# Attention kernel: the row of score maxima turned by VectorE and moved by DMA, its steps placed earlier

## The chip, the core and the metric

One core of a Trainium2 chip. The metric is the device time of one execution in microseconds (us); lower is better. TensorE multiplies matrices into PSUM, VectorE and ScalarE work on PSUM and SBUF, GpSimd on SBUF alone, and SyncE (SP) and ScalarE issue the DMA transfers, each into a queue of its own.

## The reference, cut to what matters

Eight batches of 256 queries attend to 1601 keys in 16 heads, and a feed-forward stage on one row per batch and a gate follow. The change is in the attention.

```python
x = x + xattn(layernorm(x), ctx)          # x (8, 256, 256), ctx (8, 1601, 64)
q_r = einsum(q_big, W_qr)                 # queries of 16 heads, 64 wide
k_r = einsum(kv_rope, W_kr)
scores = einsum('bhsr,bhlr->bhsl', q_r, k_r)
attn = softmax(scores, axis=-1)           # the maximum of a row of scores is taken off first
ctx_c = einsum('bhsl,bld->bhsd', attn, kv_rope)
```

## The kernel before

Everything is one program with an instruction stream for each engine; the order of each is written out by hand, and semaphores join them. The work goes by batch (8), by pair of heads (8 a batch, 64 in all, numbered `g`) and by step (13 a pair, `t` from 0 to 12, one for each tile of 128 keys; the last tile has 65). A pair holds 512 columns: two heads of 256 queries.

In each step TensorE makes the scores of one tile of keys for pair `p`, transposed (keys in the partitions, queries in the columns), by two matmuls into `ps_s` (L747, L748). The second carries the small parts of the operands, and one row of it, row 64 of `qq`, holds minus the maximum of each query, so that the scores come out shifted. ScalarE takes the exponential (L473). GpSimd, or VectorE at steps 2 and 9, makes the low part of the probabilities (`make_low`, L210), and six steps later (`LAG`) TensorE multiplies the probabilities with the keys (`p_kv`, L666, L669, L676).

The maxima are found one pair ahead. In each step TensorE makes one tile of scores of a later pair, untransposed (queries in the partitions), in one of three banks of `ps_m` (`maxima`, L620; the thirteenth, short one is L623), and VectorE reduces it (`read_maxima`, L942). `EARLY` (3) says how many of the 13 are made in the pair before the last one: steps 0 to 9 of pair `p` make numbers 3 to 12 for `p + 1`, and steps 10 to 12 make numbers 0 to 2 for `p + 2`. At step 10 VectorE reduces the 16 partial maxima of a query to one, negated, in `negm` (`negate_max`, L950). At step 11 TensorE turns its four columns into a row by four matmuls with the identity (`max_row`, L631) into `ps_x`, and ScalarE copies that row, divided by 16, into row 64 of the next pair's `qq` (`copy_row`, L386). The scores of step 0 of the next pair wait for this copy (`mrow_copied`).

The bank `ps_x` is shared by the queries, the turned keys, the context that is turned back, the row of maxima and the parts of the projection behind the attention. TensorE waits in `take_x` until the previous user is done with it. The queries for pair `p + 2` are made at step 3 (`queries`, L608). ScalarE rounds them (`high_part`, L386) in the same step and moves them at step 4 by two transfers (`move_high`); VectorE makes their low part at step 4 (`low_part`, L931); and SP moves both parts by four transfers (`move_queries`), which wait for each part in turn. The first maxima of a pair wait for all six transfers.

The projection behind the attention of the batch before ends in `ps_x` at step 0 of pair 2 (L692), and VectorE reads it there (`post_a`, L979). Pairs 4 to 6 hold the rest of that stage. Ahead of the first pair lies a lead-in with the folded weights, the first queries and the first row; SP then issues 17 loads for later stages ahead of the first batch's transfers.

## Time and profile before

| | |
|---|---|
| median of 3 runs | 1149.35 us (1148.54 to 1155.92) |
| the profiled execution | 1147.16 us, its span 1145.4 us |
| TensorE busy | 1067.0 us (93%) |
| VectorE busy | 883.4 us (77%) |
| GpSimd busy | 889.1 us (78%) |
| ScalarE busy | 656.4 us (57%) |
| mean granted clock of TensorE | 0.963 of full speed |

The span runs from the first to the last instruction; the profiled execution's own time has 1.8 us more around it. Busy shares are of the span. Matmuls overlap, so that TensorE's busy time says that work was under way, not that it ran at its peak.

### The profile page before, as it was taken

The numbers are of one execution on the slowest core, as the hardware profiler recorded it, in microseconds if no ns is written. First come the engines' busy times: TensorE is split into PE (matmuls) and PEld (weight loads), VectorE is DVE, ScalarE is ACT, GpSimd is POOL, SyncE is SP. The second block draws the span as 40 slices with busy tenths as digits, with TensorE's granted clock in tenths as the row PEclk, the third lists the DMA queues.
The fourth block names the chain that finished last, engine by engine and source line by source line (L and its number), as shares of the span: only waits on it lengthen the run. The fifth ranks groups of instructions, "written<-read, shape, count | busy, mean of one in ns | idle before, by whom it ended". The sixth has DMA issues, their size and how long they took to land.

```text
span 1145.4 us, 35018 instructions
## 1 busy us (share of the span) xinstructions
PE 1067.0 (93%) x14644; PEld 713.7 (62%) x14644; DVE 883.4 (77%) x1573; ACT 656.4 (57%) x1179; POOL 889.1 (78%) x956
## 2 busy tenths in 40 slices
PE   5789999999999999999999999999999999999361
PEld 4436666766666666666676666666666666667240
DVE  5488888687877888778868887788878787887448
ACT  1546666566655756565656665566656665666322
POOL 0339988799888978898879988797889886877713
PEclk9989999999999999999999999999999999999555
DMA  9120001000100001000100010000100020000002
GB/s 339 58 77 16 21 19 30 13 17 18 30 16 15 24 15 29 11 20 19 30 12 18 18 30 16 16 20 17 30 12 21 19 89 10 14 16 2 1 2 74
DMA packets 42526, 35.93 MB, mean 31 GB/s; under 512 B 7864, under 2 KB 39416, under 8 KB 41920
## 3 DMA queue, kind: packets, MB, share of 16 engines
q1 hardware_dynamic: 31552, 25.29, 7.4%
q10 hardware_dynamic: 10816, 8.40, 2.4%
q8 instruction: 116, 1.90, 0.7%
q14 instruction: 42, 0.34, 0.1%
HBM read 17.27 MB, written 2.10 MB: 17 GB/s over the span
## 4 chain that ended last, share of the span: by engine, by line
PE 86%; DVE 8%; issue 2%; ACT 2%; DMA 1%; POOL 1%; ACTq 1%; SPq 0%; DVEq 0%; POOLq 0%
PE ps_s L748 15%; PE ps_s L747 15%; PE ps_m L620 14%; PE ps_o L666 9%; PE ps_o L669 8%; PE ps_o L676 8%; PE ps_x L608 3%; PE ps_x L692 3%; DVE mx L942 2%; PE ps_x L631 2%; PE ps_x L684 1%; PE ps_x L719 1%; DMA plo_all<-wqr_dram 1%; PE ps_s L564 1%; PE ps_s L565 1%
## 5 line engine op out<-in xcount | busy, mean ns | idle before, releaser
L210 POOL TENSOR_TENSOR plo_all<-big 128x512 f16<-128x512 f32 x640 | 688.2, 1094 | 170.2 <-ACT big L473 168.9
L942 DVE TENSOR_REDUCE mx<-ps_m 128x1 f32<-128x512 f32 (+1 forms) x832 | 545.4, 666 | 183.5 <-PE ps_m L620 153.1
L473 ACT ACTIVATE big<-ps_s 128x512 f32<-128x512 f32 x768 | 457.1, 597 | 336.4 <-PE ps_s L748 329.4
L748 PE MATMUL ps_s<-qq,k_hx 96*128 96x512 f16 (+1 forms) x832 | 317.8, 382 | 0.0
L747 PE MATMUL ps_s<-qq,k_hl 128*128 128x512 f16 (+1 forms) x832 | 316.2, 380 | 1.4 <-ACT big L473 1.4
L620 PE MATMUL ps_m<-k_hl,qq 128*128 128x512 f16 x768 | 292.2, 381 | 4.5 <-ACT k_hl L386 3.5
L666 PEld LDWEIGHTS ps_o<-k,big 128*128 128x128 bf16 x3072 | 185.6, 97 | 122.7
L669 PE MATMUL ps_o<-k,big 128*128 128x64 f16 x3072 | 219.5, 193 | 0.0
L676 PE MATMUL ps_o<-k,plo_all 128*128 128x65 f16 x3072 | 218.3, 193 | 0.0
L666 PE MATMUL ps_o<-k,big 128*128 128x65 f16 x3072 | 217.5, 193 | 0.0
L210 DVE TENSOR_TENSOR plo_all<-big 128x512 f16<-128x512 f32 x128 | 168.1, 1314 | 0.0
L669 PEld LDWEIGHTS ps_o<-k,big 128*128 128x128 bf16 x3072 | 146.2, 98 | 0.0
L676 PEld LDWEIGHTS ps_o<-k,plo_all 128*128 128x128 f16 x3072 | 144.6, 97 | 0.1
L620 PEld LDWEIGHTS ps_m<-k_hl,qq 128*128 128x128 f16 x768 | 76.2, 99 | 100.6 <-DVE mx L942 7.3
L747 PEld LDWEIGHTS ps_s<-qq,k_hl 128*128 128x128 f16 (+1 forms) x832 | 81.5, 98 | 3.4 <-ACT big L473 2.0
L748 PEld LDWEIGHTS ps_s<-qq,k_hx 96*128 96x128 f16 (+1 forms) x832 | 82.4, 99 | 0.8 <-issue 0.5
L319 POOL TENSOR_TENSOR tables<-tables 128x256 f32<-128x256 f32 (+3 forms) x64 | 55.1, 860 | 26.9 <-DMA tables<-kv_last_dram 26.3
L210 POOL TENSOR_TENSOR plo_last<-pr_last 65x512 f16<-65x512 f32 x64 | 66.7, 1043 | 0.0
L608 PE MATMUL ps_x<-xnt,mw 128*128 128x256 f16 x384 | 52.2, 272 | 2.4 <-DVE mw L921 1.4
L608 PEld LDWEIGHTS ps_x<-xnt,mw 128*128 128x128 f16 x384 | 37.1, 97 | 20.9 <-DVE mw L921 1.6
L473 ACT ACTIVATE pr_last<-ps_s 65x512 f32<-65x512 f32 x64 | 37.9, 593 | 14.5 <-PE ps_s L748 14.5
L386 ACT ACTIVATE qq<-ps_x 1x512 f16<-1x512 f32 x64 | 37.6, 587 | 5.7 <-PE ps_x L631 4.1
(189 smaller groups left out, 914.2 us busy)
## 6 DMA issues: line engine op xcount, KB each, us to landing
qq<-q_hi SPq DMA_DIRECT2D x128, 32.0 KB, 1.9
qq<-q_hi ACTq DMA_DIRECT2D x128, 32.0 KB, 1.9
qq<-q_lo SPq DMA_DIRECT2D x128, 32.0 KB, 1.8
tables<-kv_dram SPq DMA_DIRECT2D x8, 384.0 KB
big<-wq_dram ACTq DMA_DIRECT2D x1, 2048.0 KB, 14.8
xs<-x_dram SPq DMA_DIRECT2D x4, 512.0 KB, 17.4
big<-wo_t_dram SPq DMA_DIRECT2D x1, 2048.0 KB, 13.0
tables<-d_w_dram SPq DMA_DIRECT2D x2, 1024.0 KB, 7.0
```

The costliest lines, as they stand in the source:

```text
L210: eng.tensor_tensor(probs_lo(t)[0:r, :], probs(t)[0:r, :], probs_hi(t)[0:r, :], ALU.subtract).then_inc(done, 1)
L319: pool.tensor_tensor(*ops[k % 6]).then_inc(prep, 1)
L386: return act.activation(out_, in_, ACT.Copy, **kw)
L473: act.activation(probs(t)[0:r, :], ps_s[0:r, (p * KT + t) % 2, :], ACT.Exp, scale=1.0 / SC).then_inc(p_done, 1)
L608: mm = pe.matmul(ps_x[:, 0:S], mw[wi][:, mt, p * 128:(p + 1) * 128], xn_hl[xi][:, slice(n * S + mt * B * S, n * S + mt * B * S + S)], star ...
L620: mm = pe.matmul(ps_m[:, j % 3, :], qq[p % 4][:, 0, a:a + 128], k_hl[par][:, c:c + 512], start=True, stop=True)
L666: pe.matmul(d[:, q // 2, q % 2, :], probs_hi(t)[:, q * 128:(q + 1) * 128], k3[par][:, t, 0:OW], start=(t == 0 and q == 0), stop=False, ski ...
L669: pe.matmul(d[:, q // 2, q % 2, HIGH:OW], probs_hi(t)[:, q * 128:(q + 1) * 128], k3[par][:, t, LOW:LOW + DC], start=False, stop=False, ski ...
L676: mm = pe.matmul(d[:, q // 2, q % 2, :], probs_lo(t)[:, q * 128:(q + 1) * 128], k3[par][:, t, 0:OW], start=False, stop=(t == KT - 1), skip ...
L747: pe.matmul(ps_s[0:r, j % 2, :], k_hl[par][:, c], qq[p % 4][:, 0, :], start=True, stop=False)
L748: pe.matmul(ps_s[0:r, j % 2, :], k_hx[par][:, c], qq[p % 4][0:96, 1, :], start=False, stop=True).then_inc(st_done, 1)
L942: dve.tensor_reduce(o, i, AX.X, ALU.max).then_inc(mx_read, 1)
```

## The change

`EARLY` goes from 3 to 5: the maxima of a pair end at step 7 of the pair ahead of it instead of step 9, and are negated at step 8. The queries are made at step 2 instead of 3, and their rounding, their first move and their low part come one step earlier too. TensorE's `max_row` and ScalarE's `copy_row` go. In their place VectorE writes the negated maxima in 32 bits, scales them into four columns of a 16-bit tile `negh`, and turns that tile in blocks of 32x32 into `negt`, where each block of 32 queries has its four values of 128-query groups in four partitions. Four small transfers bring these rows into row 64 of `qq`: two issued by SP, behind the queries' transfers, and two by ScalarE behind the exponential of step 9. The scores of step 0 wait for all four (`in_max`). `ps_x` no longer holds the row. Elsewhere `ctx_low` keeps its step 10, which is now written as such.

```diff
@@ -34,7 +34,7 @@
 SPLIT_MT = tuple((mt, w, x) for mt in range(2) for w, x in SPLIT)
 LAG = 6
 MX_OPS = 13
-EARLY = 3
+EARLY = 5
 LO_D = (2, 9)
 LO_P = tuple(t for t in range(KT) if t not in LO_D)
 KC = 130
@@ -91,9 +91,10 @@
         inv = sb("inv", [128, 2, ST])
         ctx_m = sb("ctx_m", [128, ST, 2, DC])
         mxs = [sb(f"mx{i}", [128, 16]) for i in range(2)]
-        negm = sb("negm", [128, 4], BF16)
+        negm = sb("negm", [128, 4])
+        negh = sb("negh", [128, 32], F16)
+        negt = sb("negt", [128, 32], F16)
         ident = sb("ident", [128, 128])
-        identb = sb("identb", [128, 128], BF16)
         identh = sb("identh", [128, 128], F16)
         u = sb("u", [128, ST, DM])
         ut = sb("ut", [128, 2, S])
@@ -161,7 +162,7 @@
         q_done, qh_done, ql_done = sem("q_done"), sem("qh_done"), sem("ql_done")
         in_qq = [sem("in_qq0"), sem("in_qq1")]
         mx_done, mx_read, negm_done = sem("mx_done"), sem("mx_read"), sem("negm_done")
-        mrow_done, mrow_copied = sem("mrow_done"), sem("mrow_copied")
+        negh_done, negt_done, in_max = sem("negh_done"), sem("negt_done"), sem("in_max")
         st_done, p_done, lo_d, lo_p, pv_done = (sem(s) for s in ("st_done", "p_done", "lo_d", "lo_p", "pv_done"))
         inv_done, ctx_norm = sem("inv_done"), sem("ctx_norm")
         ct_done, ct_copied, ct_low = sem("ct_done"), sem("ct_copied"), sem("ct_low")
@@ -258,10 +259,18 @@
                 sp.wait_ge(kt_copied, n * 2 + (i + 1))
                 sp.dma_start(k_hx[par][0:64, key_half(i)], k_hl[par][0:64, key_half(i)]).then_inc(in_kx, 16)
 
+            def move_maxima(p, g):
+
+                sp.wait_ge(negt_done, g + 1)
+                row = qq[p % 4][64:65, 1, :].rearrange("o (i b q) -> o b i q", i=4, b=4)
+                for b in range(2):
+                    sp.dma_start(row[:, b, :, :], negt[32 * b:32 * b + 4, :]).then_inc(in_max, 16)
+
             move_queries(0, 0)
             move_queries(1, 1)
             for i in range(2):
                 move_keys(0, 0, i)
+            move_maxima(0, 0)
             sp.dma_start(gw[:, :, :], gate_w.rearrange("(t p) m -> p t m", p=128)).then_inc(in_gate, 16)
             sp.dma_start(gb[:, :], gate_b.partition_broadcast(128)).then_inc(in_gate, 16)
             for dst, src in ((aggs, agg_w), (bcs, bc_w)):
@@ -281,8 +290,11 @@
                     for i, (src, w) in enumerate(((d1_w, HID), (d2_w, DM))):
                         sp.dma_start(tables[:, i * 2 * HID:(i + 1) * 2 * HID].rearrange("p (t m) -> p t m", m=w),
                                      src.rearrange("(t p) m -> p t m", p=128)).then_inc(in_dw, 16)
-                for p in range(NP - 2 if last(n) else NP):
-                    move_queries((p + 2) % NP, n * NP + p + 2)
+                for p in range(NP):
+                    if not (last(n) and p >= NP - 2):
+                        move_queries((p + 2) % NP, n * NP + p + 2)
+                    if not (last(n) and p == NP - 1):
+                        move_maxima((p + 1) % NP, n * NP + p + 1)
                     if not last(n) and p in (3, 5):
                         move_keys(n + 1, 1 - par, (p - 3) // 2)
 
@@ -304,7 +316,7 @@
                     pool.wait_ge(in_raw, n * (16 * RAW_DMAS) + 16 * RAW_DMAS)
                     if first(n):
                         pool.wait_ge(in_tab, 32)
-                        pool.wait_ge(pads, 15)
+                        pool.wait_ge(pads, 16)
                 else:
                     pool.wait_ge(prep, n * PREP_OPS + k)
                 c = HALVES[k // 6]
@@ -438,16 +450,18 @@
                 for h in range(2):
                     act.dma_start(qq[p % 4][64:128, 0, h * S:(h + 1) * S], q_hi[p % 2][64 * h:64 * h + 64, :]).then_inc(in_qq[p % 2], 16)
 
-            def copy_row(p, g):
-
-                act.wait_ge(mrow_done, g + 1)
-                copy(qq[p % 4][64:65, 1, :], ps_x[64:65, :], scale=1.0 / SC).then_inc(mrow_copied, 1)
+            def move_maxima(p, g):
+
+                act.wait_ge(negt_done, g + 1)
+                row = qq[p % 4][64:65, 1, :].rearrange("o (i b q) -> o b i q", i=4, b=4)
+                for b in range(2, 4):
+                    act.dma_start(row[:, b, :, :], negt[32 * b:32 * b + 4, :]).then_inc(in_max, 16)
 
             def ctx_high(par, p, g):
                 act.wait_ge(ct_done, g + 1)
                 copy(ctx_n[par][:, p, 0:S], ps_x[:, 0:S]).then_inc(ct_copied, 1)
 
-            act.wait_ge(pads, 15)
+            act.wait_ge(pads, 16)
             high_part(0, 0)
             move_high(0, 0)
             high_part(1, 1)
@@ -458,7 +472,7 @@
                 act.wait_ge(fold, 10 + i + 1)
                 copy(flat(nw[0][:, 2 * i:2 * i + 2, :]), (ps_s[:, 0, :], ps_s[:, 1, :], ps_o[:, 0, :], ps_o[:, 1, :])[i],
                      scale=SW).then_inc(fold_copied, 1)
-            copy_row(0, 0)
+            move_maxima(0, 0)
 
             def batch(n, par):
                 for p in range(NP):
@@ -473,15 +487,15 @@
                         act.activation(probs(t)[0:r, :], ps_s[0:r, (p * KT + t) % 2, :], ACT.Exp, scale=1.0 / SC).then_inc(p_done, 1)
                         if t == 6 and not last(n) and p == 5:
                             copy_keys(n + 1, 1 - par, 1)
-                        if t == 3 and not (last(n) and p >= NP - 2):
+                        if t == 2 and not (last(n) and p >= NP - 2):
                             act.wait_ge(in_qq[p % 2], n * (QQ_DMAS * 4) + QQ_DMAS * (p // 2 + 1))
                             high_part(p, g + 2)
-                        if t == 4 and not (last(n) and p >= NP - 2):
+                        if t == 3 and not (last(n) and p >= NP - 2):
                             move_high((p + 2) % NP, g + 2)
                         if t == 8 and started:
                             ctx_high(par if p else 1 - par, (p - 1) % NP, g - 1)
-                        if t == 11 and not (last(n) and p == NP - 1):
-                            copy_row(p + 1, g + 1)
+                        if t == 9 and not (last(n) and p == NP - 1):
+                            move_maxima(p + 1, g + 1)
                         if t == 12 and not last(n) and p == 3:
                             copy_keys(n + 1, 1 - par, 0)
                         if last(n) and p == NP - 1 and t < 8:
@@ -591,7 +605,7 @@
 
             pe.wait_ge(xt_low, B - 1)
             pe.wait_ge(fold_copied, 6)
-            pe.wait_ge(dve_const, 2)
+            pe.wait_ge(dve_const, 1)
             for i in range(2):
                 keys_turned(0, 0, i, first_key_bank(i))
 
@@ -623,13 +637,6 @@
                         mm = pe.matmul(ps_m[:, 1, i * LAST:(i + 1) * LAST], qq[p % 4][:, 0, i * 128:(i + 1) * 128],
                                        k_hl[par][:, L - LAST:L], start=True, stop=True)
                 mm.then_inc(mx_done, 1)
-
-            def max_row(g):
-
-                pe.wait_ge(negm_done, g + 1)
-                for i in range(4):
-                    mm = pe.matmul(ps_x[64:65, i * 128:(i + 1) * 128], negm[:, i:i + 1], identb[:, :], start=True, stop=True)
-                mm.then_inc(mrow_done, 1)
 
             pe.wait_ge(fold_low, 4)
             pe.wait_ge(xt_low, B)
@@ -649,7 +656,6 @@
                                        start=True, stop=True)
                     if j % 2:
                         mm.then_inc(fold, 1)
-            max_row(0)
             pe.wait_ge(in_qq[1], QQ_DMAS)
             for j in range(EARLY):
                 maxima(0, 1, 1, j)
@@ -722,7 +728,7 @@
 
             def batch(n, par):
                 m = n - 1
-                free = (mrow_copied, n * NP + 1)
+                free = (ql_done, 2) if first(n) else (ct_low, n * NP - 1)
 
                 def take_x(after):
 
@@ -739,7 +745,7 @@
                         c = key_cols(t)
                         r = c.stop - c.start
                         if t == 0:
-                            pe.wait_ge(mrow_copied, g + 1)
+                            pe.wait_ge(in_max, g * 64 + 64)
                             if p == 0:
                                 pe.wait_ge(in_kx, n * 32 + 32)
                         if not (first(n) and j < 2):
@@ -761,15 +767,12 @@
                         if t == 6 and not last(n) and p == 5:
                             take_x((kt_copied, n * 2 + 4))
                             keys_turned(n + 1, 1 - par, 1)
-                        if t == 3 and not (last(n) and p >= NP - 2):
+                        if t == 2 and not (last(n) and p >= NP - 2):
                             take_x((ql_done, g + 3))
                             queries(n if p < NP - 2 else n + 1, (p + 2) % NP, g + 2)
                         if t == 8 and started:
                             take_x((ct_low, g))
                             ctx_turned(g - 1)
-                        if t == 11 and ahead:
-                            take_x((mrow_copied, g + 2))
-                            max_row(g + 1)
                         if t == 12:
                             if p == 1 and not first(n):
                                 take_x((post, m * POST_OPS + 1))
@@ -874,10 +877,10 @@
                 pad(k_hx[i][64:65, :], SC, 7)
             for i in range(4):
                 pad(qq[i][64:96, 1, :], 0.0)
+            pad(negh[:, 4:32], 0.0)
             pad(consts[:, 0, :], 1.5)
             pad(consts[:, 1, :], -1.0)
             dve.wait_ge(in_small, 16)
-            dve.tensor_copy(identb[:, :], ident[:, :]).then_inc(dve_const, 1)
             dve.tensor_copy(identh[:, :], ident[:, :]).then_inc(dve_const, 1)
 
             for i in range(B * ST):
@@ -944,11 +947,14 @@
             def negate_max(p, g):
 
                 dve.wait_ge(mx_read, g * MX_OPS + MX_OPS)
+                dve.tensor_reduce(negm[:, :], mxs[p % 2][:, :].rearrange("p (k i) -> p i k", k=4), AX.X, ALU.max,
+                                  negate=True).then_inc(negm_done, 1)
+                dve.wait_ge(negm_done, g + 1)
+                dve.tensor_scalar(negh[:, 0:4], negm[:, :], 1.0 / SC, None, ALU.mult).then_inc(negh_done, 1)
                 if not (g == 0):
-                    dve.wait_ge(mrow_done, g)
-                with nc.allow_low_precision("a shift that cancels in the softmax"):
-                    dve.tensor_reduce(negm[:, :], mxs[p % 2][:, :].rearrange("p (k i) -> p i k", k=4), AX.X, ALU.max,
-                                      negate=True).then_inc(negm_done, 1)
+                    dve.wait_ge(in_max, g * 64)
+                dve.wait_ge(negh_done, g + 1)
+                dve.transpose(negt[:, :], negh[:, :]).then_inc(negt_done, 1)
 
             def low_probs(g, t):
                 dve.wait_ge(p_done, g * KT + (t + 1))
@@ -1029,11 +1035,11 @@
                             read_maxima(p + 1, g + 1, t + EARLY)
                         if t == KT - EARLY and ahead:
                             negate_max(p + 1, g + 1)
-                        if t == KT - EARLY and started:
+                        if t == 10 and started:
                             ctx_low(par if p else 1 - par, (p - 1) % NP, g - 1)
                         if t >= KT - EARLY and not (last(n) and p >= NP - 2):
                             read_maxima(p, g + 2, t - (KT - EARLY))
-                        if t == 4 and not (last(n) and p >= NP - 2):
+                        if t == 3 and not (last(n) and p >= NP - 2):
                             dve.wait_ge(in_qq[p % 2], n * (QQ_DMAS * 4) + QQ_DMAS * (p // 2 + 1))
                             low_part(p, g + 2)
                         if t and t - 1 in LO_D:
```

## Rows read from the trace of the kernel before

**Rows 1.** Page: busy time of each engine; share of each in the chain
```profile
PE 1067.0 (93%) x14644; PEld 713.7 (62%) x14644; DVE 883.4 (77%) x1573; ACT 656.4 (57%) x1179; POOL 889.1 (78%) x956
...
PE 86%; DVE 8%; issue 2%; ACT 2%; DMA 1%; POOL 1%; ACTq 1%; SPq 0%; DVEq 0%; POOLq 0%
```

**Rows 2.** Timeline of TensorE, pair 7, batch 3, steps 3 to 12 (start, length us)
```profile
548.94 0.38 PE L747 MATMUL ps_s<-qq,k_hl 128*128 128x512 f16 x1
...
550.61 0.38 PE L747 MATMUL ps_s<-qq,k_hl 128*128 128x512 f16 x1
...
553.65 0.38 PE L747 MATMUL ps_s<-qq,k_hl 128*128 128x512 f16 x1
...
554.67 0.38 PE L747 MATMUL ps_s<-qq,k_hl 128*128 128x512 f16 x1
...
555.90 0.38 PE L747 MATMUL ps_s<-qq,k_hl 128*128 128x512 f16 x1
...
556.82 0.38 PE L747 MATMUL ps_s<-qq,k_hl 128*128 128x512 f16 x1
...
557.84 0.38 PE L747 MATMUL ps_s<-qq,k_hl 128*128 128x512 f16 x1
...
558.27 0.38 PE L620 MATMUL ps_m<-k_hl,qq 128*128 128x512 f16 x1
558.58 0.38 PE L631 MATMUL ps_x<-identb,negm 128*1 128x128 bf16 x4
...
559.28 0.38 PE L747 MATMUL ps_s<-qq,k_hl 128*65 128x512 f16 x1
```

**Rows 3.** Waits: who waited for whom, us in total, times, longest
```profile
DVE mx L942 <- PE ps_m L620: 153.1, 306, 2.9
...
PEld ps_x L631 <- issue: 26.8, 63, 0.4
```

**Rows 4.** Timeline of VectorE, the same pair, steps 6 to 9
```profile
553.90 1.30 DVE L942 TENSOR_REDUCE mx<-ps_m 128x1 f32<-128x512 f32 x2
...
556.66 0.43 DVE L942 TENSOR_REDUCE mx<-ps_m 128x4 f32<-128x260 f32 x1 [0.45 <-PE ps_m L623]
```

**Rows 5.** Timeline of ScalarE, the same pair: the exponential of step 10
```profile
558.47 0.60 ACT L473 ACTIVATE big<-ps_s 128x512 f32<-128x512 f32 x1 [0.42 <-PE ps_s L748]
```

**Rows 6.** Line L991, ns min/median/max; timelines of VectorE and GpSimd there
```profile
L991 DVE TENSOR_SCALAR ve<-mv x8: 169/587/590, 226.1 to 1062.9; 128x2 f32<-128x2 f32 x8
...
599.20 0.58 DVE L991 TENSOR_SCALAR ve<-mv 128x2 f32<-128x2 f32 x1
...
598.72 1.04 POOL L210 TENSOR_TENSOR plo_all<-big 128x512 f16<-128x512 f32 x1 [1.02 <-ACT big L473]
```

**Rows 7.** Line L439: us to landing; line L272: one issue's ns, min/median/max
```profile
DMA to landing us min/median/max: 1.7/1.9/3.5
...
L272 SPq DMA_DIRECT2D ib<-in_beta_dram x1: 292/292/292, 63.0 to 63.0; - x1
```

**Rows 8.** Timelines of TensorE and VectorE, pair 2 of batch 4
```profile
596.80 0.38 PE L620 MATMUL ps_m<-k_hl,qq 128*128 128x512 f16 x1
...
596.81 0.68 DVE L979 SCALAR_TENSOR_TENSOR u<-ps_x,xs 128x512 f32<-128x512 f32 x1
...
602.87 0.39 PE L747 MATMUL ps_s<-qq,k_hl 128*128 128x512 f16 x1 [0.61 <-ACT big L473]
```

**Rows 9.** Lead-in: a window (busy us by engine, granted clock); VectorE's and SP's timelines
```profile
71.35:74.40 3.05, 3.05 (x9) 1.13 (x9) 2.42 (x5) 2.36 (x3) 1.04 (x2) 0.50 0.00 0
...
69.97 0.18 DVE L950 TENSOR_REDUCE negm<-mx 128x4 bf16<-128x16 f32 x1
...
58.88 0.59 SPq L265 DMA_DIRECT2D gw<-gate_w_dram  x1
...
66.23 0.39 SPq L235 DMA_DIRECT2D tables<-kv_last_dram  x1
76.78 1.11 SPq L251 DMA_DIRECT2D qq<-q_hi  x2
```

## The prediction

> **What bounds the kernel now.** I read the page's totals first, then the chain that ended last, then one pair in order of time, then the waits. TensorE is busy 93% of the span and carries 86% of the chain [rows 1]. A step begins with the first scores matmul (L747). In the pair shown these stand 1.02 us apart in an ordinary step (553.65 to 554.67), 1.67 with the queries in it (548.94 to 550.61), 1.23 with the context turned (554.67 to 555.90), 0.92 with the short thirteenth maxima (555.90 to 556.82), and 1.44 with the row of maxima, L631 (557.84 to 559.28) [rows 2]. The starts leave no time between one step's matmuls and the next's, while VectorE waited 153.1 us for L620 [rows 3]. So a pair lasts as long as TensorE takes to issue it: what leaves TensorE's order is worth its full time, and what is added elsewhere costs nothing until its result comes late.
>
> **Removed.** `max_row`: four matmuls, and the holes around them that the waits call "issue" (63 times) without a releaser [rows 3]. The step should fall from 1.44 to 1.02: 0.42 us, 63 times = **-26.5 us** (the first of the 64 rows belongs to the lead-in). ScalarE loses the copy of the row; nothing, since it is busy 57% and its exponential waits 0.42 us for TensorE in an ordinary step [rows 5]. The `identb` copy lies under the first loads: nothing.
>
> **Maxima and queries earlier.** Each step still holds one maxima, so that work is only shifted. The last maxima move from step 9 to 7, the queries from 3 to 2, the first maxima that need them from 10 to 8: six steps between, where there were seven. VectorE makes the low part about 3.5 us after step 2 starts (queries 1.67, then 0.85 to the end of step 3's matmul, its read 0.6, the part 0.4); two issues take SP 1.1, the last landing comes near 6.0. Step 8's maxima are due at 1.67+4x1.02+0.92+0.43 = 7.1 [rows 2]. Hidden by 1.1 us; with that cover gone, each 0.1 us would cost 62x0.1 = 6 us.
>
> **The new way of the row, ordinary pair.** Before, the two reads behind the normalising end at 555.20, 1.55 us after step 7's start at 553.65 [rows 2, 4]. The same chain of VectorE work now has 0.65 less (the step with the queries, 1.67 against 1.02, lies ahead of it), and its last read is the short one (0.43 for 0.69): the thirteenth maxima are read 1.55+0.65-0.26 = 1.94 after step 7 starts. Three instructions follow. The reduction takes 0.18 [rows 9]. The scaling to 16 bits is a tensor_scalar between SBUF tiles. Its nearest row is L991: 0.169 at the least, 0.587 in the median, and the one shown ends at 599.78, right behind the GpSimd instruction that it met (598.72+1.04) [rows 6]. So it costs 0.17 to 1.21; with GpSimd busy 78% [rows 1] and half an instruction left on average I take 0.17+0.78x0.52 = 0.58. No row shows the turn. Its bounds are 0.17, the shortest instruction, and 1.21 again; it moves 32 elements, nearest to the short rows, so 0.2. With 0.04 between them the turned row stands at 1.94+0.22+0.62+0.24 = 3.0.
>
> The Trainium skill, "GPSIMD Engine Reference", 1. Specifications, says that GpSimd shares its SBUF interfaces with VectorE instructions that use two ports or read two SBUF tensors. Taken strictly, the scaling meets GpSimd in every pair, as the median of L991 has it; this is the mechanism of the first rival, and the turned row would then stand at 3.0 to 3.6. Only the Trainium skill, "VectorE: DVE Perf Modes", The three transpose paths, has a price for a turn, 311 ns for 128x128; by it the row would stand 0.1 later and the sum be the same, and no run here shows it.
>
> **The four transfers.** Each moves four pieces of 64 bytes from four partitions into one row. An issue onto 8 partitions took SP 0.29 us; the query transfers, 64 partitions each, landed after 1.7 to 3.5, in the median 1.9 [rows 7]. None this small is shown, so 1.7 to 3.5 are the bounds, and I take the median. SP's second is issued at 3.4 and lands at 5.3. ScalarE reaches its two when the exponential of step 9 is sent off, 0.63 into that step [rows 5], at 0.92+1.23+0.63 = 2.8; it waits 0.2 for the turned row and lands at 5.3 too. The next pair's scores start at 0.92+1.23+4x1.02 = 6.2. **Hidden, 0.9 to spare.** Behind ScalarE's wait stands the exponential of step 10, due at 3.8; the issues end at 3.7, and it could be some 0.8 late before the scores of step 12, two steps on, had to wait. On SP the next pair's queries stand behind the wait; they are not due before that pair's step 2.
>
> **VectorE's reads.** The thirteenth maxima overwrite, in step 7, the bank read for step 5. By the chain above that read ends 0.3 after step 7's start (1.94 less the short read 0.35, a read 0.6, the normalising 0.7), and the matmul is due at 0.43: almost no room. I put 0.05 us on 49 ordinary pairs and 0.2 on the seven fifth pairs, where VectorE has key work's contention on top: **+4** (0 to 15).
>
> **Pair 2 of a batch, 7 times.** Its queries now need the bank that VectorE's L979 reads. They would come right behind L620 of step 2, at 596.80+0.22; L979 ends at 597.49 [rows 8]: 0.5 late, and the VectorE work queued behind it makes the thirteenth maxima about 0.4 late. It already stalls, 0.61 ahead of step 7 in the batch shown [rows 8]; I count 0.4 of that as covered. So **+3.5** (0 to 6).
>
> **Lead-in.** The first row went from the end of its reduction, 70.15, to the first scores, 71.35, in 1.2 us. Now it takes two instructions with GpSimd idle (0.45), two issues (0.35) and 1.9 to land: +1.5. TensorE was at the 1.2 GHz level (granted 0.50) from 71.35 to 74.40, after it had waited for VectorE to read the last maxima [rows 9]; if the level stays as much longer as the wait does, +0.7. And SP waits for the row, to 70.6, ahead of 17 loads that it issued from 58.88 to 66.62; they now end near 79, and the transfers of the next queries, issued from 76.78 before, follow them [rows 9]: step 8 of the first pair waits some 1.5. Together **+3.7** (1.5 to 7).
>
> **Sum.** -26.5+4+3.5+3.7 = -15.3. Against the profiled execution's own 1147.16 us: 1131.9. The lowest run shown lies 1.4 above that execution, the median 2.2, both less than the bounds of one term. So **1132 us**; the likeliest case's own range is 1123 to 1138.
>
> **Rivals.**
> *VectorE becomes the bound.* Both new instructions meet a whole GpSimd instruction: 1.6 us a pair over what I took. For it: L991's median, and the 0.1 us of room at step 7. Against: VectorE's waiting for L620, 153.1 us, is 2.4 a pair [rows 3], of which the shorter pair takes 0.4 and my own terms 0.8, so 0.4 a pair would be left over and TensorE would wait: 1132-4+49x0.4 = 1148. Chance 0.14, mostly at part of this price (1138 to 1148).
> *Slower: the row lands late.* Place: the wait ahead of the first scores of each pair. Up to a landing of 2.8 us (1.9+0.9) it is hidden; at 3.05 the gain is gone (15.3/63 = 0.24), and from 3.25 on the kernel is over 1% slower. With the longest landing seen, 3.5, in every pair: 1132+63x0.7 = 1176. For it: small pieces, all to one partition, which no row shows. Against: the median of 1.9 over 128 transfers [rows 7]. Chance 0.09.
> *The hole stays.* L631 starts at 558.58, 0.1 later than a matmul behind L620 would, and nothing names what held it. If that belongs to step 11's order and not to `max_row`, 63x0.1 = 6.3 us of the gain are missing: 1138. Against: no other step of the pair has it. Chance 0.05.
> *All is hidden.* Reads in time, pair 2 unchanged, lead-in +1.5: 1122. Chance 0.08.
> The forecast keeps 0.64.
>
> **Chances.** A measurement of this kernel tells about 1% (11.5 us) from no change, so faster means under 1137.9. Faster: the forecast, the hidden case and a little of the first and third rivals, 0.75. Same: the rest of those two, 0.16. Slower: the late row, 0.09. The range 1123 to 1145 leaves out the late row, half of the hidden case and part of the first rival.
>
> **What would show it.** Right: step 11 at 1.02, pairs 0, 1, 3, 4, 6 and 7 shorter by 0.4, no idle time ahead of L747 in step 0, the turned row about 3 us behind step 7's start. Wrong: TensorE waiting for VectorE's reads at steps 7 to 9 of ordinary pairs; a landing over 2.8 us and idle time ahead of step 0; exponentials of step 10 later by over 0.8; first scores much behind 73.

## The result and the profile after

The changed kernel takes 1181.07 us in the median (1173.0 to 1194.48), the kernel before 1148.94 beside it: 1.0244 times as long, 95% interval 1.0212 to 1.0276. It is **slower by 2.4%** where 1.3% faster was forecast (15.3 us of 1147.16). The ratio is of the fast runs alone: the one of 1194.48 lies over 1.5% above the fastest of its kernel and counts as slow. The profiled execution of after took 1175.5 us (span 1173.7), 28.3 more than that of before.

The page's busy times and shares of the chain, as in [rows 1]:

```profile
PE 1058.0 (90%) x14388; PEld 714.9 (61%) x14388; DVE 911.0 (78%) x1701; ACT 615.3 (52%) x1115; POOL 882.6 (75%) x956
...
PE 77%; DVE 11%; ACT 4%; issue 3%; ACTq 2%; DMA 2%; POOL 1%; SPq 0%; DVEq 0%; POOLq 0%
```

TensorE's 256 matmuls of the row are gone, yet its share of the chain fell from 86% to 77%: it now waits. To see where, I took the starts of every step's first scores matmul (L747 before, L753 after) from both traces and subtracted step by step. The 28.3 us come apart like this:

| part | forecast | measured |
|---|---|---|
| step 11 of the pairs | -26.5 | -18.2 |
| VectorE's late reads (measured: the five pairs that it holds up) | +4 | +32.8 |
| pair 2, batches 1 to 7 | +3.5 | +1.1 |
| pair 4, batches 1 to 7 | 0 | +5.4 |
| up to the first scores | +2.2 | +4.9 |
| the rest | +1.5 | +2.3 |
| sum | -15.3 | +28.3 |

The 32.8 sit in pair 5 of batches 0, 1, 2 and 4 and in pair 2 of batch 0, 5 to 8 us in each; pair 5 alone, by which the runs below are read, is up 23.4 over the eight batches. TensorE in pair 5 of batch 1, steps 7 to 12 (start, length, engine, line; in brackets the idle time before and who ended it):

```profile
289.85 0.38 PE L753 MATMUL ps_s<-qq,k_hl 128*128 128x512 f16 x1
...
295.21 0.40 PE L637 MATMUL ps_m<-k_hl,qq 128*128 128x65 f16 x4 [4.76 <-DVE mx L945]
...
296.07 0.62 PE L753 MATMUL ps_s<-qq,k_hl 128*128 128x512 f16 x1
...
298.22 0.38 PE L753 MATMUL ps_s<-qq,k_hl 128*128 128x512 f16 x1
...
300.26 0.38 PE L753 MATMUL ps_s<-qq,k_hl 128*128 128x512 f16 x1
...
301.27 0.38 PE L753 MATMUL ps_s<-qq,k_hl 128*65 128x512 f16 x1
```

Step 11 lasts 1.01 (300.26 to 301.27), as forecast. But step 7, 0.92 in an ordinary pair, lasts 6.22, because the thirteenth maxima (L637) wait for VectorE to read the bank, and step 8 lasts 2.15 instead of 1.23, since the clock has fallen. The same stretch by windows (busy us of each engine, then the granted clock): TensorE is at its 1.2 GHz level (0.50) from 295.20 on, after 0.59 us of work in 5.35, and for most of step 8 (0.56).

```profile
289.85:295.20 5.35, 0.59 (x8) 0.10 (x4) 5.35 (x4) 1.13 (x2) 5.00 (x5) 0.94 0.02 6
295.20:296.07 0.87, 0.86 (x16) 0.87 (x17) 0.77 (x3) 0.00 (x0) 0.00 (x0) 0.50 0.00 0
296.07:298.22 2.15, 2.15 (x21) 1.34 (x19) 1.83 (x6) 0.81 (x2) 0.39 (x1) 0.56 0.01 4
```

VectorE and GpSimd in that pair, from step 4 on:

```profile
286.97 0.41 DVE L934 SCALAR_TENSOR_TENSOR q_lo<-ps_x,q_hi 128x256 f16<-128x256 f32 x1
287.30 6.65 DVE L211 TENSOR_TENSOR plo_all<-big 128x512 f16<-128x512 f32 x1
287.37 7.48 POOL L211 TENSOR_TENSOR plo_all<-big 128x512 f16<-128x512 f32 x7
293.88 1.27 DVE L945 TENSOR_REDUCE mx<-ps_m 128x1 f32<-128x512 f32 x2
```

VectorE's own low probabilities (L211), 0.68 when undisturbed, stand for 6.65 us beside seven GpSimd instructions without a gap. The maxima's reads are queued behind them. That is the stall; I call it a lock-out. Over the whole trace, the same line (ns, min/median/max), the scaling L953, the turn L957 and ScalarE's new issues L458:

```profile
L211 DVE TENSOR_TENSOR plo_all<-big x128: 677/994/6749, 82.2 to 1082.7; 128x512 f16<-128x512 f32 x128
...
L953 DVE TENSOR_SCALAR negh<-negm x64: 169/920/2919, 71.5 to 1063.6; 128x4 f16<-128x4 f32 x64
...
L957 DVE STREAM_TRANSPOSE negt<-negh x64: 211/211/214, 71.7 to 1064.6; 128x32 f16<-128x32 f16 x64
...
L458 ACTq DMA_DIRECT2D qq<-negt x128: 581/650/1427, 71.9 to 1065.4; - x128
```

In the trace of before, the longest of the 128 took 3.21 us and the median was higher; the first of each fifth pair took 2.0 to 2.15 in six of eight batches:

```profile
L210 DVE TENSOR_TENSOR plo_all<-big x128: 679/1434/3210, 76.3 to 1054.6; 128x512 f16<-128x512 f32 x128
```

The waits of after (us, times, longest), beside [rows 3]:

```profile
DVE mx L945 <- PE ps_m L634: 166.8, 228, 2.9
ACT big L487 <- PE ps_o L682: 38.4, 30, 2.8
...
PEld ps_m L637 <- DVE mx L945: 26.2, 8, 5.6
...
PEld ps_s L753 <- ACT big L487: 12.9, 27, 1.4
...
PEld ps_x L622 <- DVE u L985: 6.0, 7, 0.9
```

The transfers of the row do not appear as something that L753 waits for. VectorE, with 166.8 us of waiting for the maxima left, is not the bound on average; it is late in a few places.

**Why step 11 gave only 18.2.** In 21 of 63 pairs it lasts over 1.14. Batch 1, pair 1, VectorE, ScalarE and ScalarE's issues:

```profile
227.55 1.15 DVE L953 TENSOR_SCALAR negh<-negm 128x4 f16<-128x4 f32 x1
...
228.51 0.60 ACT L487 ACTIVATE big<-ps_s 128x512 f32<-128x512 f32 x1 [0.36 <-PE ps_s L754]
228.81 0.21 DVE L957 STREAM_TRANSPOSE negt<-negh 128x32 f16<-128x32 f16 x1
...
229.05 1.42 ACTq L458 DMA_DIRECT2D qq<-negt  x2
...
230.58 1.08 ACT L487 ACTIVATE big<-ps_s 128x512 f32<-128x512 f32 x2 [1.47 <-PE ps_s L754]
```

The scaling met GpSimd (1.15), ScalarE waited for the turned row, and its two issues took 1.42. So the exponential of step 10 starts about 1 us late, and the scores of step 12 follow 1.31 behind those of step 11. That is the 12.9 us of L753 waiting for ScalarE. The longest scaling of all, 2.92 in pair 5 of batch 3, stood behind more than one GpSimd instruction too, and made the longest of these steps, 2.68.

**Pair 4.** Step 5 takes 1.65 instead of 1.02 in six batches and 2.50 in a seventh. ScalarE's issues of the queries (L451) now stand at step 3, where `normalise_u` stands as well; before they came a step later. Pair 4, batch 3:

```profile
528.13 0.60 ACT L487 ACTIVATE big<-ps_s 128x512 f32<-128x512 f32 x1 [0.35 <-PE ps_s L754]
528.13 1.18 ACTq L451 DMA_DIRECT2D qq<-q_hi  x2
...
529.57 1.08 ACT L530 ACTIVATE u<-u,nmu,rs 128x256 f32<-128x256 f32 x2
530.55 1.06 ACT L487 ACTIVATE big<-ps_s 128x512 f32<-128x512 f32 x2
```

**Lead-in**, VectorE's and the queues' timelines, beside [rows 9]:

```profile
71.27 0.18 DVE L950 TENSOR_REDUCE negm<-mx 128x4 f32<-128x16 f32 x1
...
71.93 1.34 SPq L267 DMA_DIRECT2D qq<-negt  x2
71.93 2.09 ACTq L458 DMA_DIRECT2D qq<-negt  x2
73.31 0.44 SPq L274 DMA_DIRECT2D gw<-gate_w_dram  x1
...
81.10 1.19 SPq L252 DMA_DIRECT2D qq<-q_hi  x2
```

The row's reduction starts 1.3 later than before (71.27 for 69.97), the two queues need 1.34 and 2.09 for their issues, and the first scores start at 76.24 instead of 71.35.

### The profile page after: what moved, and what is told of

It is laid out like the page before. It is cut to its first block, busy times and chain, and to the rows that moved or that the text cites. A ratio compares the mean times of both kernels' runs of the same rounds, so it can differ in the third digit from the quotient of the medians.

```text
span 1173.7 us, 34763 instructions
## 1 busy us (share of the span) xinstructions
PE 1058.0 (90%) x14388; PEld 714.9 (61%) x14388; DVE 911.0 (78%) x1701; ACT 615.3 (52%) x1115; POOL 882.6 (75%) x956
## 4 chain that ended last, share of the span: by engine, by line
PE 77%; DVE 11%; ACT 4%; issue 3%; ACTq 2%; DMA 2%; POOL 1%; SPq 0%; DVEq 0%; POOLq 0%
PE ps_s L753 14%; PE ps_s L754 14%; PE ps_m L634 12%; PE ps_o L675 7%; PE ps_o L682 7%; PE ps_o L672 7%; PE ps_x L622 4%; PE ps_x L698 3%; DVE plo_all L211 3%; ACT big L487 2%; DVE mx L945 2%; ACTq L458 1%; PE ps_x L690 1%; PE ps_x L725 1%; DMA plo_all<-wqr_dram 1%
## 5 line engine op out<-in xcount | busy, mean ns | idle before, releaser
L211 POOL TENSOR_TENSOR plo_all<-big 128x512 f16<-128x512 f32 x640 | 682.5, 1090 | 204.3 <-ACT big L487 204.3
L945 DVE TENSOR_REDUCE mx<-ps_m 128x1 f32<-128x512 f32 (+1 forms) x832 | 532.9, 662 | 172.8 <-PE ps_m L634 166.8
L487 ACT ACTIVATE big<-ps_s 128x512 f32<-128x512 f32 x768 | 452.0, 597 | 384.4 <-PE ps_s L754 339.3
L753 PE MATMUL ps_s<-qq,k_hl 128*128 128x512 f16 (+1 forms) x832 | 319.3, 384 | 11.6 <-ACT big L487 8.2
L672 PEld LDWEIGHTS ps_o<-k,big 128*128 128x128 bf16 x3072 | 191.8, 98 | 132.4 <-issue 1.8
L211 DVE TENSOR_TENSOR plo_all<-big 128x512 f16<-128x512 f32 x128 | 152.5, 1191 | 0.0
L675 PEld LDWEIGHTS ps_o<-k,big 128*128 128x128 bf16 x3072 | 147.6, 98 | 0.0
L753 PEld LDWEIGHTS ps_s<-qq,k_hl 128*128 128x128 f16 (+1 forms) x832 | 81.9, 98 | 17.6 <-ACT big L487 12.9
L211 POOL TENSOR_TENSOR plo_last<-pr_last 65x512 f16<-65x512 f32 x64 | 67.2, 1051 | 0.0
L953 DVE TENSOR_SCALAR negh<-negm 128x4 f16<-128x4 f32 x64 | 49.7, 777 | 2.2
```

The costliest lines, as they stand in the source:

```text
L211: eng.tensor_tensor(probs_lo(t)[0:r, :], probs(t)[0:r, :], probs_hi(t)[0:r, :], ALU.subtract).then_inc(done, 1)
L487: act.activation(probs(t)[0:r, :], ps_s[0:r, (p * KT + t) % 2, :], ACT.Exp, scale=1.0 / SC).then_inc(p_done, 1)
L672: pe.matmul(d[:, q // 2, q % 2, :], probs_hi(t)[:, q * 128:(q + 1) * 128], k3[par][:, t, 0:OW], start=(t == 0 and q == 0), stop=False, ski ...
L675: pe.matmul(d[:, q // 2, q % 2, HIGH:OW], probs_hi(t)[:, q * 128:(q + 1) * 128], k3[par][:, t, LOW:LOW + DC], start=False, stop=False, ski ...
L753: pe.matmul(ps_s[0:r, j % 2, :], k_hl[par][:, c], qq[p % 4][:, 0, :], start=True, stop=False)
L945: dve.tensor_reduce(o, i, AX.X, ALU.max).then_inc(mx_read, 1)
```

## The experiments

The theory from these traces: the lock-out in the fifth pairs comes from GpSimd, which in pairs 3 and 4 also prepares the next batch's keys and so works without a gap in pair 5, together with something in the new order. The rivals for that something: the shorter pair, the transport of the row, the maxima five ahead, the queries one step earlier. "Pair 5" below is the sum over the eight batches of its length less that of before; all such sums are of one profiled execution each.

**The keys earlier** (e1): the changed kernel, with GpSimd's key work spread over pairs 0 to 2 (one piece stays in pair 3).

```diff
-KEY_SLOTS = {(0, 8): 0, (0, 12): 1, (1, 6): 2, (1, 12): 3, (2, 6): 4, (2, 12): 5,
-             (3, 4): 6, (3, 12): 7, (4, 3): 8, (4, 5): 9, (4, 8): 10, (4, 12): 11}
+KEY_SLOTS = {(0, 8): 0, (0, 12): 1, (1, 3): 2, (1, 6): 3, (1, 10): 4, (1, 12): 5,
+             (2, 1): 6, (2, 4): 7, (2, 7): 8, (2, 10): 9, (2, 12): 10, (3, 12): 11}
```

> The changed kernel with GpSimd's key work for the next batch spread over pairs 0 to 2 (and one piece in pair 3) instead of ending in pairs 3 and 4. Theory A, lock-out: VectorE's low probabilities (two SBUF inputs) cannot start while GpSimd runs its instructions back to back, and in pair 5 GpSimd is some 4 us behind after its key work; with that work earlier the 5 to 6 us stalls of pair 5 (23 us over all batches) go, and the time falls from 1175 to about 1150. Theory B, the stalls come from the new order of maxima or from the row's transfers: pair 5 keeps its stalls, about 1175.

1149.03 us, 0.9993 of before (0.9977 to 1.0009). Pair 5: -0.8 instead of +23.4. But one long lock-out is left, in pair 3 of batch 0:

```profile
L211 DVE TENSOR_TENSOR plo_all<-big x128: 679/1104/7334, 83.0 to 1058.2; 128x512 f16<-128x512 f32 x128
```

So GpSimd's backlog from the keys is needed for the stalls in pair 5. What makes the one in pair 3 isn't shown.

**The first row behind SP's loads** (e2): `move_maxima(0, 0)` behind the 17 loads instead of ahead of them.

```diff
-            move_maxima(0, 0)
             sp.dma_start(gw[:, :, :], ...
...
                 if not last(n):
                     load_keys(n + 1)
+                    if first(n):
+                        move_maxima(0, 0)
```

> The changed kernel with SP's two transfers of the first row issued behind the 17 loads of the lead-in, not ahead of them. Theory A: the first keys for GpSimd and the queries of pair 2 are no longer late; the first scores come at about 73 instead of 76.2, and pair 2 of the first batch loses its 7.5 us stall, since GpSimd is not behind there: about 1164. Theory B (SP's order is hidden, the 7.5 us have another cause): under 4 us gained, about 1172.

1162.14 us, 1.0103 (1.0021 to 1.0185). First scores at 74.78, 1.5 earlier than in after and still 3.4 later than before. The lock-out of batch 0 pair 2 is still there (+7.7), so the moved loads did not cause it; what does stays open. The time is near the 1164 of Theory A by luck: most of the gain it counted on did not come, but pair 5 had two stalls instead of four, with nothing changed there. How many come varies from one execution to the next, which fits the 13.6 us between 1173.0 and 1186.63 of after's own runs. And the scaling can be locked out as well: one of 4.80 us made step 11 last 4.57 in pair 4 of batch 4 (the pair +5.9).

```profile
L954 DVE TENSOR_SCALAR negh<-negm x64: 170/919/4795, 71.2 to 1054.2; 128x4 f16<-128x4 f32 x64
```

**The old pace** (e3): four matmuls more in step 11, as long as the old ones, whose result nobody reads.

```diff
+                        if t == 11 and ahead:
+                            take_x((ct_low, g) if started else free)
+                            for i in range(4):
+                                pe.matmul(ps_x[64:65, i * 128:(i + 1) * 128], k_hl[par][:, i:i + 1], identh[:, :], start=True, stop=True)
```

> The changed kernel with four matmuls of 128 columns more on TensorE in step 11 of each pair, into a bank that nobody reads, so that a pair is again as long as before. It adds 63 x 0.42 = 26 us of work. Theory A with pace as the cause (the shorter pair puts GpSimd behind): the stalls of pair 5 go, 25 us, so that the time stays near 1175 although work was added. If the stalls come from the order or from the two new VectorE instructions, they stay and the time is about 1200.

1177.08 us, 1.0233 (1.0140 to 1.0326). That is the time that was named for the pace as the cause, but not for its reason: the stalls did not go. Two lock-outs of 5.6 to 5.8 are left in pair 5 (+9.7) with the pair as long as before, and a scaling of 4.37 holds up pair 4 of batch 2 (+4.0). Since two instead of four also came in e2, e3 alone leaves open whether the pace adds to them; that the shorter pair isn't needed, e4 shows.

**Before with the new order alone** (e4): `EARLY` 5 and the queries a step earlier, the row still turned by TensorE at step 11.

```diff
-EARLY = 3
+EARLY = 5
...
-                        if t == 3 and not (last(n) and p >= NP - 2):
+                        if t == 2 and not (last(n) and p >= NP - 2):
                             take_x((ql_done, g + 3))
```

> The kernel before with the new order alone: maxima five steps ahead, queries, their rounding, first move and low part one step earlier; the row is still turned by TensorE at step 11 and copied by ScalarE, no small transfers, no scaling. Theory A with pace: no stall of pair 5 over 1 us, some 0.6 us a batch in pair 2 and 0.7 in pair 4, about 1158. If the order is the cause of the stalls: 1175 to 1185.

1186.12 us, 1.0311 (1.0272 to 1.0351); pair 5 +28.3, six lock-outs (three of them begin in step 11 of pair 4), first scores at 74.64. Order alone makes the loss, with step 11 as long as before; neither the shorter pair nor the row's transport nor VectorE's two new instructions are needed. The first scores come 3.3 later than before, with five early maxima instead of three ahead of them. But e5, with the same lead-in, has them 1.1 later, and e13 to e15, with the lead-in of before, 1.4 to 1.8: executions differ by that much, and how much of the 4.9 us is the order's isn't shown.

**The order in two halves** (e5, e6), both on the kernel before. e5 sets `EARLY = 5` and leaves the queries; e6 moves projection, rounding, first move and low part one step earlier and leaves `EARLY = 3`.

```diff
-                        if t == 4 and not (last(n) and p >= NP - 2):
+                        if t == 3 and not (last(n) and p >= NP - 2):
                             dve.wait_ge(in_qq[p % 2], ...
                             low_part(p, g + 2)
```

> The kernel before with the maxima five steps ahead and nothing else of the change (queries at step 3, row by TensorE at step 11). The queries' transfers land about 6 us after the queries' step begins and step 8 now follows it by five steps: 0.7 us or less of waiting a pair. Theory A1 (the tight bank: the thirteenth maxima at step 7 need the read that stands behind VectorE's low probabilities): stalls of 3 us and more in pair 5, 1165 to 1185. Theory A2 (the earlier queries and low part move VectorE's low probabilities to a bad moment of GpSimd's run): pair 5 without such stalls, 1150 to 1165, the rest from the late queries.

> The kernel before with queries, their rounding, first move and low part one step earlier and nothing else (maxima three steps ahead, row by TensorE). Theory A1: the thirteenth maxima keep their room at step 9, so that a lock-out of up to some 3 us is hidden; pair 5 loses under 1 us a batch, pair 2 0.6 and pair 4 0.6: 1150 to 1160. Theory A2: pair 5 stalls by 3 to 6 us in several batches, 1165 to 1185.

e5: 1190.38 us, 1.0353 (1.0313 to 1.0394), but otherwise: step 8 waits for the queries' transfers in almost every pair (+30.4 over all step 8), and pair 5 is up by 6.3 only, without a lock-out over 3.5 us. e6: 1185.39 us, 1.031 (1.0271 to 1.0348), and all of it in pair 5 (+31.3) and pair 4 (+5.1, as in after); the sums of the other pairs are within 0.5. So the queries one step earlier make the lock-outs:

```profile
L210 DVE TENSOR_TENSOR plo_all<-big x128: 678/1107/6983, 77.5 to 1091.9; 128x512 f16<-128x512 f32 x128
```

**GpSimd alone** (e8): what does VectorE wait for, with nothing else at work? GpSimd makes 200 subtractions like the low probabilities, back to back; VectorE makes its own between PSUM reads.

```python
pool.tensor_tensor(pool_out[:, ...], big[:, :], big[:, :].bitcast(BF16)[:, 1::2], ALU.subtract)
...
dve.tensor_tensor(dve_out[:, :], big_d[:, :], big_d[:, :].bitcast(BF16)[:, 1::2], ALU.subtract)
```

> The disputed waits by themselves: none of the attention is computed. GpSimd runs 200 subtractions of 128x512 back to back; meanwhile VectorE issues, between reads of PSUM at changing distances, 12 low parts of 128x512 (two SBUF inputs), 12 scalings of 128x4 to 16 bits and 12 turns of 128x32. Theory A: the PSUM reads (0.68) and the turns (0.21) never wait; low parts and scalings wait for the end of at least one GpSimd instruction (0.2 to 1 us), and some low parts for several (2 to 7 us). If VectorE is only slowed and not locked out, no low part takes over 1.5 us.

```profile
L70 DVE TENSOR_TENSOR plo_d<-big_d x12: 691/958/1504, 6.1 to 36.5; 128x512 f16<-128x512 f32 x12
```

Never over 1.50: VectorE waits for the GpSimd instruction under way and is let in. The scalings took up to 1.06, the turns 211 to 213 ns. The several instructions that Theory A expected for some low parts did not come: GpSimd without a gap isn't enough for the long ones.

**The neighbour on VectorE** (e9, e10). Here (e6, after) the low probabilities stand right behind the low part of the queries. e9 puts that pair of instructions beside GpSimd, again without the attention; e10 swaps the two in the changed kernel.

```diff
+                        if t and t - 1 in LO_D:
+                            low_probs(g, t - 1)
                         if t == 3 and not (last(n) and p >= NP - 2):
...
                             low_part(p, g + 2)
-                        if t and t - 1 in LO_D:
-                            low_probs(g, t - 1)
```

> None of the attention is computed: GpSimd runs 300 subtractions of two SBUF inputs (128x512, float32 and bfloat16 to float16) back to back, and VectorE runs three patterns of 16 each, with two to six PSUM reads of about 0.7 us between them: a low part of the queries (PSUM and SBUF input) with a two-SBUF-input subtraction behind it without a wait, a PSUM read with the same subtraction behind it without a wait, and the subtraction with the low part behind it. Theory that a subtraction standing right behind the low part is locked out for several GpSimd instructions: 4 to 7 us in some of the 16 of the first pattern, at most 1.5 us in the second and third, as the 0.69 to 1.50 us of the run with waits before each. Rival, that the neighbour on VectorE does not matter and the lock-out in the attention has to do with what GpSimd waits for: at most 1.5 us in all three patterns.

> One edit on the changed kernel: at step 3 VectorE makes the low probabilities of step 2 first and the queries' low part behind them, so that the low probabilities stand behind a PSUM read of the maxima again, as in the kernel before. Theory that the neighbour makes the long lock-out: no low probabilities over 3.5 us in the fifth pairs, the five stalls of 5 to 7 us there gone (pair 5 summed over the batches from +23 us to about 0), and the time about 1150 (1146 to 1156). Rival, that the order of the whole pair (GpSimd's phase against VectorE's) makes it: stalls of 4 to 7 us remain in several batches of the fifth pair, and the time is 1165 to 1182.

The neighbour theory fell twice. In e9 none of the 48 took over 1.45. e10 took 1179.35 us, 1.0233 (1.0185 to 1.0281): pair 5 +20.7, four lock-outs of 5.3. And the swap had a price of its own: with the low part later, its transfers come late for step 8.

```profile
PEld ps_m L634 <- DMA qq<-q_lo: 40.6, 51, 2.1
```

**Other engines beside GpSimd** (e12), again without the attention: five stretches, with nothing else; ScalarE's exponentials; ScalarE making GpSimd's inputs, with a semaphore for each; transfers too; matmuls in their place.

```python
pool.wait_ge(p_done, n - 2 * RUN + 1)      # third stretch on: each input by ScalarE
...
pool.tensor_tensor(plo_p[:, c], big[:, c], hi(big[:, c]), ALU.subtract)
```

> None of the attention is computed: in five stretches GpSimd makes 100 subtractions of 128x512 back to back and VectorE 16 of its own between PSUM reads. In the first stretch nothing else runs; in the second ScalarE runs exponentials of its own; in the third ScalarE makes GpSimd's inputs, three or four ahead of it, and GpSimd waits for each by a semaphore; the fourth adds SBUF to SBUF transfers, the fifth 200 matmuls of 512 columns in place of them. Theory that VectorE's long lock-outs need another engine at work beside GpSimd: in the first stretch at most 1.5 us for each of VectorE's 16, as in the earlier runs without attention, and from the stretch on that has what is needed some of 2.5 to 7 us. Rival, that neither ScalarE, nor transfers, nor TensorE nor the wait for ScalarE's semaphore matters: at most 1.5 us in all five stretches, and what makes the long ones in the attention stays open.

```profile
L110 DVE TENSOR_TENSOR plo_d<-big_d x80: 691/1077/1528, 9.9 to 493.8; 128x512 f16<-128x512 f32 x80
```

The same in all five, at most 1.53. The theory that one of these makes the long lock-outs fell for this kernel without the attention.

**The earlier queries part by part** (e13 to e15), on the kernel before. e13 moves the projection and its rounding to step 2 and nothing else; e14 moves ScalarE's transfers to step 3 too; e15 VectorE's low part in their place.

```diff
-                        if t == 3 and not (last(n) and p >= NP - 2):
+                        if t == 2 and not (last(n) and p >= NP - 2):
                             act.wait_ge(in_qq[p % 2], ...
                             high_part(p, g + 2)
```

> On the kernel before, only the projection by TensorE and its rounding by ScalarE move from step 3 to step 2; ScalarE's transfers and VectorE's low part stay at step 4. Theory that the low part's place on VectorE, one instruction ahead of the low probabilities, makes the lock-out: none here, no low probabilities over 3.5 us and the fifth pairs as before, time within 3 us of before. Rival that the earlier rounding shifts ScalarE and so GpSimd's inputs: lock-outs of 4 to 7 us in some of the fifth pairs, +5 to +30 us.

> As the run that moves the projection and the rounding alone, with ScalarE's two transfers of the high part issued at step 3 in place of 4 as well. Theory that VectorE's low part does it: no low probabilities over 3.5 us, but pair 4 up by about 0.6 us a batch (some 5 us in all), because the transfers stand ahead of the normalisation of u at step 3: about 1154. Rival that transfers under way at step 3 make the lock-out: 4 to 7 us in several fifth pairs, 1165 to 1185.

> As the run that moves the projection and the rounding alone, with VectorE's low part at step 3 in place of 4 as well, ScalarE's transfers left at step 4. Theory that the low part's place on VectorE does it: lock-outs of 4 to 7 us in five or six of the eight fifth pairs, +25 to +30 us, and pair 4 as before: about 1178. Rival that ScalarE's earlier work or transfers do it: no low probabilities over 3.5 us and a time within 5 us of before.

One execution each: 1179.83, 1186.35 and 1162.21 us beside 1151.11; pair 5 +23.9, +32.9 and +13.0 (four, five and three lock-outs over 3.5 us begin in it, and one more in a pair 4 in e13 and in e14); pair 4's step 5 up by 0.6 in e14 alone, which puts that loss on ScalarE's transfers. The theory that VectorE's low part does it missed in e13 and e14: the projection and the rounding alone bring the lock-outs, with VectorE's own order untouched. e15 came between its two theories; since the number of stalls differed by two in e2 with nothing changed there, the three times can't be ranked. Pair 5, batch 5 of e13:

```profile
790.58 6.47 POOL L210 TENSOR_TENSOR plo_all<-big 128x512 f16<-128x512 f32 x6
790.68 0.69 DVE L942 TENSOR_REDUCE mx<-ps_m 128x1 f32<-128x512 f32 x1 [0.98 <-PE ps_m L620]
791.29 4.86 DVE L210 TENSOR_TENSOR plo_all<-big 128x512 f16<-128x512 f32 x1
```

The read now waits 0.98 for TensorE, which made the queries in the step before it; in the trace of before the queries come behind it, and the low probabilities of the same pair start 0.65 sooner after the pair's start. So what the earlier queries change for them is, as far as these rows go, when they ask, against GpSimd's run; no run moves that moment alone.

**The remedies together** (e7, e11). e7 is the changed kernel with the keys of e1, the first row of e2, `normalise_u` at step 5 of pair 4, and no scaling: row 64 of the keys holds 1 instead of 16, and the reduction writes the 16-bit tile itself. e11 has e10's swap too.

```diff
-                pad(k_hx[i][64:65, :], SC, 7)
+                pad(k_hx[i][64:65, :], 1.0, 7)
...
-                            if p == 4 and t == 3:
+                            if p == 4 and t == 5:
                                 normalise_u(n - 1)
...
-                dve.tensor_scalar(negh[:, 0:4], negm[:, :], 1.0 / SC, None, ALU.mult).then_inc(negh_done, 1)
```

> The changed kernel with four remedies together: key work spread over pairs 0 to 2, the first row's transfers behind the 17 loads, the normalising of the batch before on ScalarE at step 5 of pair 4 instead of 3, and no scaling (the reduction writes 16 bits, the key row that meets the maxima is 1 instead of 16). Theory A: first scores near 74.5, no stall over 3 us in pair 5 nor in the first batch, pair 4 0.7 shorter: 1149 less 1, 8, 4.5 and about 2 for the scaling, so 1133. If the scaling or the lead-in are no part of the loss: 1140 to 1145.

> The version with the four remedies (the key row of ones, so that VectorE's scaling of the maxima falls away; the next batch's keys loaded over the first three pairs; the normalisation of u two steps later; the first row behind SP's 17 loads), and with the low probabilities ahead of the queries' low part too. Theory of the neighbour: the two stalls that were left (batch 0 pair 4 +1.2, batch 7 pair 4 +3.5 us) go as well: 1133 to 1138. Rival: they stay or move, and the time is that of the version without this edit, 1137 to 1142.

e7: **1139.54 us**, 0.9917 of before (0.9885 to 0.9949), 0.8% less and the fastest here, but not the 1133 of Theory A. Its step 11 gains 26.4 over the 63 pairs, the forecast to a tenth: with the scaling's wait gone, ScalarE's issues are early enough. Of that, 10.6 are left in the profiled execution: the first scores stand at 75.36 (+4.0, near 74.5 expected), and everything else together loses 11.8, 3.5 of it in pair 4 of the last batch, where the longest low probabilities took 3.70. Pair 5 gains 3.9. e11: 1153.58 us, 1.0034 (1.0021 to 1.0047), outside what theory and rival had named; the swap costs step 8 another 18 us beside e7.

```profile
PEld ps_m L635 <- DMA qq<-q_lo: 38.9, 55, 1.7
```

## Why the prediction was wrong

**Right.** A pair lasts as long as TensorE takes to issue it, and step 11 falls to 1.01; e7 gives the whole 26.4. The transfers of the row are hidden in after: nothing waits for them between the pairs. The turned row stands 2.1 to 3.4 us behind step 7's start in 57 of 63 pairs, 3.0 forecast; five of the other six are the held-up ones. Pair 2's queries wait for `post_a`'s read as forecast, 0.54 longer in step 2, and the old stall ahead of step 7 covered nearly all of it: 1.1 us are left over seven batches.

**Wrong: VectorE's reads, +4 (0 to 15); measured +32.8.** This is the step that failed. I had put 0.2 us on each fifth pair for the contention with GpSimd, as a shift of reads that are late by a little, with no row behind the 0.2. In the undisturbed pairs the room was enough: step 7 is 0.92 in them. In four fifth pairs, and in pair 2 of batch 0, one instruction ahead of the reads grew to some 6 us, from some 2 in most fifth pairs of before, and with the clock's fall each such pair lost 5.4 to 8.0. Where the prediction does price a meeting with GpSimd, for the scaling, its bound is one GpSimd instruction (1.21 in all). The trace of before has already more than that, 3.21 at the longest, a row that the prediction does not use. The rival "VectorE becomes the bound" pointed at the right engine, but through the two new instructions in each pair, at 1148. The loss is mostly in an old instruction in a few pairs, and e4 and e6 have it without the new ones; of the new ones the turn never waited, and the scaling went past the bound in three of 64 pairs (2.92 at the longest; 4.80 in e2).

The Trainium skill, "SBUF — State Buffer", section "SBUF: two separate sides", says that a VectorE instruction with two SBUF inputs and a GpSimd instruction that reads SBUF share a port pair, and that whichever starts first has it for its whole instruction. The traces agree that VectorE waits for whole GpSimd instructions: for the one under way in e8, e9 and e12 (0.68 to 1.53), for six in the attention (6.65). Which of the two comes next when one ends, this section does not say, and that is where the attention and the three kernels differ.

**Wrong: the cover of ScalarE's issues.** The limit that I gave, an exponential of step 10 about 0.8 late, was about right; the two issues were sized at 0.7 together, from one of SP's at 0.29 [rows 7], and measured 0.65 each. With the scaling's 0.92 or more the limit is passed: 8.3 us of step 11's gain (e7, without the scaling, has them back; e1, with it and the keys spread, 4.7 of them). The trace of before had a nearer row, ScalarE's own issues of the queries:

```profile
L439 ACTq DMA_DIRECT2D qq<-q_hi x128: 468/576/1929, 52.3 to 1017.0; - x128
```

**Missed: pair 4, +5.4.** Under "Maxima and queries earlier" the queries were followed on TensorE, VectorE and SP, but not their first move on ScalarE, where it now meets `normalise_u` at step 3.

**Lead-in: right in kind, short in size.** +2.2 to the first scores was forecast, +4.9 measured. I left out that two more maxima, and their reads, now stand ahead of the first scores. With the row still turned by TensorE, that order shows 3.3 in e4 and 1.1 in e5, and executions with an unchanged lead-in differ by up to 1.8; how the 2.7 us that were missed divide isn't shown.

**What stays open.** Why one phase of VectorE against GpSimd's run loses one GpSimd boundary and another five. In the fifth pairs it needs the keys' backlog (e1) and a shift of the queries (e13). The traces of after and the experiments hold 32 lock-outs over 3.5 us in fifth pairs. In 20 of them VectorE got in only when GpSimd had run out of inputs, since TensorE waited for VectorE and ScalarE, which makes those inputs, for TensorE; in the other 12 it got in ahead of one that was waiting. (The window above is one of the 12; ScalarE was down to 1.13 us of work in 5.35 there as well.) Neither the offset of VectorE's request to GpSimd's instructions nor the number of inputs that GpSimd had ready told won boundaries from lost ones, beyond this: over the 14 traces with the attention a waiting VectorE lost 2 of 587 boundaries at which GpSimd had no input ready, and 266 of 1075 at which it had one to three, where e8, e9 and e12 show none lost. Two things that the three kernels without the attention leave out are untested: there VectorE reads and writes tiles of its own, where in the attention both engines work on `big` and `plo_all`, and it has at most one more instruction ready behind the one that waits.

## What to carry to other kernels

Before moving a step in a kernel in which GpSimd runs without gaps, read the longest duration, not the median, of each VectorE instruction that is seen to wait for GpSimd (here those with two SBUF inputs, and the scaling), and ask what is queued behind it: a reorder that saves 0.4 us a pair can turn a hidden 2 us wait into an open 6 us one. Follow a moved step on every queue that issues for it, ScalarE's above all, where two issues stand in the way of the next exponential. And where part of a change loses, look for the part that doesn't: the row by transfer gave step 11 its full 26 us once the scaling, the keys and two orders were out of its way, though the kernel as a whole kept only 9.4 of them.

## What the runs showed of the hardware

- A VectorE instruction of 0.68 us with two SBUF inputs stood 6.65 us beside GpSimd instructions of 1.04 in the attention, and never over 1.53 in three kernels without it (140 of them in e8, e9 and e12).
- The turn of 128x32 16-bit elements by VectorE took 211 to 214 ns in all 64 and never waited for GpSimd. The scaling of 128x4 from 32 to 16 bits between SBUF tiles took 169 to 2919 ns, in the median 920, with one of 4795 in e2; beside GpSimd alone (e8) 235 to 1056. A reduction of 128x16 to 128x4, 16-bit output included, took 178 to 186.
- An issue of a transfer of four 64-byte pieces from SBUF to SBUF took SP 622 ns and ScalarE 650 in the median, twice the 292 of a load onto 8 partitions [rows 7].
